# Causal attention with the distance bias and the mask added by TensorE in the scores' PSUM banks

## The chip, the cores and the metric

The kernel runs on one core of a Trainium2 chip. The metric is the device time of one execution in microseconds; a line of the profile such as L727 is a line of the kernel's source. TensorE (PE) multiplies, PEld is its loading of stationary operands, VectorE is DVE, ScalarE is ACT, GpSimd is POOL and SyncE is SP.

## The reference

The program is a two-layer decoder on x of 8 x 256 x 512 floats. Six blocks follow each other, each added to x: causal attention with a distance bias, a WKV recurrence, a linear layer on fp8-rounded values, banded attention, cross attention, and a routed mixture of experts. The change touches the first, for which the reference computes, on the layer-normed x:

```python
attn = jnp.einsum('bhqd,bhkd->bhqk', q, k) / math.sqrt(HEAD_DIM)
attn = attn + alibi_bias(seq_len, N_HEADS)[None] + causal_mask(seq_len)[None, None]
attn = jax.nn.softmax(attn, axis=-1)
y = jnp.einsum('bhqk,bhkd->bhqd', attn, v)
```

There are 16 heads of 32 channels and 256 positions. The bias of query i and key j is slope_h * (j - i) for j <= i, with slope_h = 2 ** (-8 / h) for h from 1 to 16; keys after the query get minus infinity. A softmax does not change when the same number is added to a whole row, so slope_h * (j - c) with any constant c gives the same probabilities.

## The kernel before

Each engine has its own instruction list, written out in order, and waits for the others through semaphores. Causal attention and the WKV recurrence share a stage: a loop over the 8 batch elements runs the attention of one batch together with the projections of the next and the recurrence of the one or two before. `Attention` (line 100) holds the plan. A unit is four heads of one tile of 128 queries; 8 units per batch, four of the first tile (t = 0, keys 0 to 127) and four of the second (t = 1, keys 0 to 255). Each of the 8 steps of a batch has a score group S(u), the turning T0 and T1 of the probabilities of the unit two steps earlier, the product V with the values of the unit three steps earlier, and other products ("q", "k", "v", "x", "turn", "proj", "wx", "wy") around them. These take turns in three shared PSUM work banks, from which ScalarE or VectorE copies; a product waits until its bank has been emptied.

TensorE's score group (`scores`, lines 712 to 731) multiplies the queries with the keys of four heads in fp32: one product of 512 columns for the first tile (L721), two for the second (L727). An fp32 product shows as two matmul records. The scores lie in two of four PSUM banks, by the parity of the unit. VectorE (`maxima`, lines 881 to 896) makes for each of the four heads slope * rel + scores, from PSUM into the SBUF tile SP (L890; rel holds j - i, and -1e33 where the key is later), waits for the last one, and takes the four row maxima from SP, negated (L896). ScalarE (`exponentials`, lines 832 to 840) reads SP, takes the exponentials with the negated maximum as bias and sums the rows (L837). TensorE turns the probabilities (L709) and multiplies with the values (L750); projections go through one helper (L673), other turnings through L679 and L791.

VectorE's order in a step is given by `order` (lines 963 to 987): its share of the attention work and its steps of the recurrence (`dve_wkv`, lines 578 to 636), among them reciprocals (L628), scans (L597, L615, L620) and products of 1024 elements (L624, L626). It empties work banks at L944 (T1), L948 (q), L954 (v), L937 and L911 (adding to x). ScalarE empties others: L824 (keys by head), L850 (T0), L854 and L856.

Before the stage VectorE prepares weights and the bf16 identity `ident_b`; TensorE turns weights (L1931). The banded stage, later, already adds a bf16 mask of 384 columns through `ident_b` in front of its scores (L1128). Cross attention takes its maxima from PSUM (L1685).

Of the kernel before, what the change touches and what calls it, by code (L numbers as in the profile page):

```python
# [15 lines left out]
BF16 = mybir.dt.bfloat16  # L16
I32 = mybir.dt.int32
U32 = mybir.dt.uint32
ALU = mybir.AluOpType
ACT = mybir.ActivationFunctionType  # L20
AX = mybir.AxisListType

P = 128
# [13 lines left out]
LN_EPS = 1e-5  # L37
FAR = -1.0e30
ROUND = 12582912.0
SLOPES = [2.0 ** (-8.0 / (h + 1)) for h in range(NH0)]  # L40


# [2 lines left out]
C_MUL = C_REL + T  # L45
C_ADD = C_MUL + WIDE
C_ROW = C_ADD + NBLK * WIDE
C_TRI = C_MUL + D
C_ONE = C_TRI + P
C_E8 = C_ONE + P  # L50
# [8 lines left out]
def constants():  # L59

    c = np.zeros((P, C_ALL), np.float32)
    p = np.arange(P)[:, None]
    c[:, C_ID:C_ID + P] = np.eye(P)
    rel = np.arange(T)[None, :] - (P + p)
    c[:, C_REL:C_REL + T] = np.where(rel <= 0, rel, -1.0e33)
    d = np.arange(WIDE)[None, :] - WIN - p % BLK
    inside = (d >= -WIN) & (d < WIN)
    c[:, C_MUL:C_MUL + WIDE] = np.where(inside, (WIN - np.abs(d) / 2.0) / WIN, 1.0)
    for b in range(NBLK):
        key = BLK * b - WIN + np.arange(WIDE)[None, :]  # L70
# [287 lines left out]
def decoder(nc, x_in, ctx_t, w_qkv0, w_o0, decay, first, w_ffn, w_qkv1, w_p1, b_p1, w_q, b_q, w_kv,  # L358
            b_k, b_v, w_p, b_p, w_gate, w0, w1, wo, consts_in, out):
    rows_dram = nc.dram_tensor("sorted_rows", (SLOT_TILES * P, ROW), F32).ap()  # L360
    with ExitStack() as ctx:
# [34 lines left out]
            return ap  # L396

        ident = cst[:, C_ID:C_ID + P]
        rel = cst[:, C_REL:C_REL + T]
        band_mul = cst[:, C_MUL:C_MUL + WIDE].rearrange("p (b k) -> p b k", b=1)  # L400
        band_add = cst[:, C_ADD:C_ADD + NBLK * WIDE]
        ones = cst[:, C_ONE:C_ONE + P]
# [20 lines left out]

        KH0 = area(W, 18432, KT_D, 4 * T).rearrange("p j (h k) -> p j h k", k=T)
        KH1 = area(W, 0, KT_D, 8 * T).rearrange("p j (h k) -> p j h k", k=T)
        SP = area(scr, 6656, 2, 4, T)
        PR = area(scr, 8704, 2, 4, T)
        PT = [area(scr, 10752 + 1024 * k, 2, 4, P) for k in range(2)]
        PTE = area(scr, 11776, 2, P, parts=4 * WIN)
# [252 lines left out]
        def pe_attention(pe, st, w_in, w_out):  # L682
# [29 lines left out]
            def scores(b, u):  # L712
                t, w, j, h0 = st.unit(u)
                k0, nk = st.keys(t)
                if t == 0 and h0 == 0:
                    copied(b, [("q", j)] if st.banded else [("q", j), ("k", j)])
                    if st.banded:
                        pe.wait_ge(st.keys_ready, b * KT_D + (j + 1))
                queries = QT[:, j, t * P:(t + 1) * P]
                if st.causal and t == 0:  # L720
                    last = pe.matmul(ps[:, 2 * (u % 2), :], queries, KH[:, j, 0:4, 0:P], start=True, stop=True)  # L721
                else:
                    for a in range(2):
                        h = h0 + 2 * a
                        keys = KH[:, j, h:h + 2, k0:k0 + nk]
                        o = ps[:, 2 * (u % 2) + a, 0:2 * nk]
                        last = pe.matmul(o, queries, keys, start=True, stop=not st.banded)  # L727
                        if st.banded:
                            last = pe.matmul(o, ident_b, outside[:, t, :, :].rearrange("p h k -> p (h k)"),
                                             start=False, stop=True)  # L730
                last.then_inc(st.scores_ready, 1)

            def values(b, u):
# [67 lines left out]
            def pass_on(kind, n, bank, use):  # L801
                if use > 0:
                    pe.wait_ge(st.free[bank], use)
                pe.sem_inc(st.full[bank], 1)

            st.run(pe, lambda b, i, step: step, work, pass_on)

        def consumer(eng, st):
# [19 lines left out]
        def act_attention(act, ch, st):  # L828
# [3 lines left out]
            def exponentials(b, u):  # L832
# [1 line left out]
                nk = st.keys(t)[1]  # L834
                act.wait_ge(st.negmax_ready, b * st.units + (u + 1))
                for h in range(4):
                    last = act.activation(PR[:, u % 2, h, 0:nk], SP[:, u % 2, h, 0:nk], ACT.Exp,  # L837
                                          bias=negmax[:, u % 2, h:h + 1],
                                          accum_out=rsum[:, t, 4 * w + h:4 * w + h + 1])
                last.then_inc(st.probs_ready, 1)  # L840
# [32 lines left out]
        def dve_attention(dve, ch, st):  # L873
            full, pass_on = consumer(dve, st)
            dve.sem_inc(st.on_ready, 1)

            def normalise_x(b):
                for t in range(TT):
# [2 lines left out]
            def maxima(b, u):  # L881
                t, w, j, h0 = st.unit(u)
                nk = st.keys(t)[1]
                dve.wait_ge(st.scores_ready, b * st.units + (u + 1))
                s = scores_at(st, u)
                sp = SP[:, u % 2, :, 0:nk]
                if st.causal:
                    bias = rel[:, P:T] if t == 0 else rel
                    for h in range(4):
                        last = dve.scalar_tensor_tensor(out=sp[:, h, :], in0=bias, scalar=SLOPES[4 * w + h],  # L890
                                                        in1=s[:, h // 2, h % 2, :], op0=ALU.mult, op1=ALU.add)
                    ch.done(last)
                else:
                    m = band_mul[:, t:t + 1, :].rearrange("p (a h) k -> p a h k", a=1).to_broadcast([P, 2, 2, nk])
                    ch.done(dve.tensor_tensor(sp.rearrange("p (a h) k -> p a h k", a=2), s, m, ALU.mult))
                dve.tensor_reduce(negmax[:, u % 2, :], sp, AX.X, ALU.max, negate=True).then_inc(st.negmax_ready, 1)  # L896

            def normalise_out(b, t):
                dve.wait_ge(st.pv_done, b * st.units + st.per_tile * (t + 1))
# [1834 lines left out]
```

## Time and profile before

| | |
|---|---|
| median of 3 runs | 2515.2 us (2511.77 to 2515.85) |
| the profiled execution | 2513.97 us, span 2512.1 us |
| TensorE busy in the span | 2161.2 us (86%) |
| VectorE | 1822.9 us (73%) |
| ScalarE | 1212.1 us (48%) |
| GpSimd | 674.7 us (27%) |
| causal attention, first to last score copy | 49.4 to 559.0 us |

The busy times are averages over six stages with different limits. The stage of the change takes about a quarter of the span, so it is read by itself, from windows of that stage and from the engines' order of time in it.

### The profile page before, as it was taken

How to read it: one execution, taken by the hardware profiler on the slowest of the kernel's cores; microseconds unless marked ns; L12 is line 12 of the kernel's file. 1: busy time of each engine (PE TensorE's matmuls, PEld its weight loads, DVE VectorE, ACT ScalarE, POOL GpSimd, SP SyncE). 2: the span in 40 equal slices, each digit the busy share in tenths (PEclk: the TensorE clock that was granted, in tenths of full speed). 3: DMA queues.
4: the chain of work that ended last, by engine and by line, in shares of the span. 5: the costliest groups of instructions: out<-in, count | busy, mean ns of one | idle time of the engine just before them, and what ended most of it. 6: DMA issues, size and time to landing. Idle time of an engine off the chain costs nothing.

```text
span 2512.1 us, 35151 instructions
## 1 busy us (share of the span) xinstructions
PE 2161.2 (86%) x11128; PEld 1689.2 (67%) x11128; DVE 1822.9 (73%) x2984; ACT 1212.1 (48%) x2230; POOL 674.7 (27%) x876
## 2 busy tenths in 40 slices
PE   4998988883578999999579999975399999999997
PEld 3666665552336878888448878864388888888885
DVE  4688888888763666666446766534399999999996
ACT  2454544441433334433224333211388888888884
POOL 1022211212432101000121211013335555555453
PEclk9999999985688999999889999755699999999998
DMA  5000000000600000000063333134313331333110
GB/s 215 1 1 9 8 8 8 8 9 9 265 0 13 13 12 15 15 12 16 12 110 81 85 82 83 29 133 179 113 43 130 144 137 54 126 144 121 62 42 8
DMA packets 85461, 160.60 MB, mean 64 GB/s; under 512 B 39482, under 2 KB 64314, under 8 KB 81152
## 3 DMA queue, kind: packets, MB, share of 16 engines
q1 hardware_dynamic: 68448, 113.75, 14.5%
q0 software_dynamic: 11312, 35.55, 4.0%
q10 hardware_dynamic: 5616, 10.23, 1.4%
q8 instruction: 46, 0.75, 0.1%
q14 instruction: 39, 0.32, 0.0%
HBM read 98.51 MB, written 33.18 MB: 52 GB/s over the span
## 4 chain that ended last, share of the span: by engine, by line
PE 64%; DVE 20%; issue 6%; POOL 4%; ACT 3%; DMA 1%; SPq 1%; DVEq 0%; ACTq 0%; POOLq 0%; PEldq 0%
PE ps L673 18%; PE ps L2378 8%; PE ps L2380 8%; PE ps L2379 8%; PE ps L1130 4%; PE ps L1449 3%; DVE scr L890 2%; PE ps L1152 2%; DVE small L523 2%; PE ps L1461 1%; DVE small L1685 1%; PE ps L2373 1%; POOL sorted_rows L2238 1%; PE ps L1141 1%; DVE small L896 1%
## 5 line engine op out<-in xcount | busy, mean ns | idle before, releaser
L2492 DVE TENSOR_TENSOR ring<-W,ring 128x1024 fp32r<-128x1024 f32 x390 | 468.8, 1251 | 30.3 <-ACT ring_last L2452 19.7
L2452 ACT CAST ring<-W 128x1024 fp32r x390 | 397.4, 1052 | 123.2 <-PE ps L2380 114.4
L673 PE MATMUL ps<-scr,W 128*128 128x256 f32 (+1 forms) x1408 | 339.6, 386 | 13.1 <-DVEq L1747 4.3
L673 PEld LDWEIGHTS ps<-scr,W 128*128 128x128 f32 (+1 forms) x1408 | 253.0, 189 | 62.6 <-issue 9.3
L673 PE MATMUL ps<-W,scr 128*128 128x512 f32 x512 | 247.0, 627 | 18.0 <-DVE scr L954 10.0
L2378 PE MATMUL ps<-ring,rows_turned 128*128 128x512 f32 x546 | 216.5, 397 | 6.4 <-DVE ring L2492 6.4
L536 POOL TENSOR_TENSOR small<-small 128x2 f32<-128x2 f32 x144 | 35.3, 245 | 669.5 <-DVE small L529 662.0
L2380 PE MATMUL ps<-ring,rows_turned 128*128 128x512 f32 x546 | 213.9, 392 | 0.0
L2379 PE MATMUL ps<-ring,rows_turned 128*128 128x512 f32 x546 | 213.8, 391 | 0.0
L837 ACT ACTIVATE scr<-scr,small 128x128 f32<-128x128 f32 (+1 forms) x256 | 113.3, 443 | 188.2 <-DVE small L896 188.1
L2536 POOL TENSOR_SCALAR scr<-scr,cst 128x512 f32<-128x512 f32 x38 | 138.6, 3648 | 196.7 <-ACT scr L2435 191.3
L673 PEld LDWEIGHTS ps<-W,scr 128*128 128x128 f32 x512 | 97.0, 199 | 128.0 <-issue 100.0
L1226 ACT COPY scr<-ps 128x512 f32<-128x512 f32 x64 | 37.5, 586 | 219.6 <-PE ps L1141 219.6
L1130 PEld LDWEIGHTS ps<-scr,W 128*128 128x128 f32 x1024 | 122.6, 192 | 3.3
L2378 PEld LDWEIGHTS ps<-ring,rows_turned 128*128 128x128 f32 x546 | 103.1, 189 | 27.7 <-issue 7.0
L1449 PE MATMUL ps<-W 128*128 128x33 f32 x768 | 120.7, 291 | 0.0
L1130 PE MATMUL ps<-scr,W 128*128 128x48 f32 x1024 | 120.4, 271 | 0.0
L2380 PEld LDWEIGHTS ps<-ring,rows_turned 128*128 128x128 f32 x546 | 102.9, 188 | 21.6
L2379 PEld LDWEIGHTS ps<-ring,rows_turned 128*128 128x128 f32 x546 | 103.0, 189 | 20.6
L1240 ACT ACTIVATE W<-ps,cst 128x256 f32<-128x256 f32 x256 | 96.9, 493 | 38.8 <-PE ps L673 38.8
L1449 PEld LDWEIGHTS ps<-W 128*128 128x128 f32 x768 | 113.6, 215 | 0.9 <-ACT W L1620 0.3
L750 PEld LDWEIGHTS ps<-scr 128*128 128x128 f32 x768 | 99.0, 200 | 19.0 <-issue 14.6
(291 smaller groups left out, 4699.7 us busy)
## 6 DMA issues: line engine op xcount, KB each, us to landing
W<-in_w SPq DMA_DIRECT2D x16, 2048.0 KB, 12.0
W<-in_wo SPq DMA_DIRECT2D x8, 2048.0 KB, 17.1
sorted_rows<-scr POOLq DMA_DIRECT2D x1, 10062.0 KB, 44.7
rowb<-sorted_rows ACTq DMA_DIRECT2D x39, 256.0 KB, 2.7
query_rows<-q_high SPq DMA_DIRECT2D x64, 128.0 KB, 3.0
key_rows<-k_high SPq DMA_DIRECT2D x64, 128.0 KB, 3.2
W<-in_w_qkv SPq DMA_DIRECT2D x2, 3072.0 KB, 12.4
W<-in_ctx_t SPq DMA_DIRECT2D x8, 512.0 KB, 3.7
```

Of the source, the lines that this page charges most:

```text
L673: last = pe.matmul(o, w(k), x(k), start=(k == 0), stop=(k == KT_D - 1))
L750: last = pe.matmul(ps[:, OB, c], PT[k][:, u % 2, h, :], V[:, k, c], start=(k == 0), stop=(k == len(st.blocks(t)) - 1))
L837: last = act.activation(PR[:, u % 2, h, 0:nk], SP[:, u % 2, h, 0:nk], ACT.Exp, bias=negmax[:, u % 2, h:h + 1], accum_out=rsum[:, t, 4 * w ...
L1130: last = pe.matmul(o[:, b * WIDE:(b + 1) * WIDE], QBD[:, g * NBLK + b, :, :].rearrange("p h q -> p (h q)"), bKT[:, j, BLK * b:BLK * b + WI ...
L1240: last = act.activation(QBD[:, (2 * n + h // 4) * NBLK:(2 * n + h // 4 + 1) * NBLK, h % 4, :], o[:, 0:T].rearrange("p (b q) -> p b q", b=N ...
L1449: last = pe.matmul(ps[:, 6 + j // 2, c:c + DH0 + 1], cPT[:, k, 4 * j + h, t * P:(t + 1) * P], cV[par][k][:, 4 * j + h, :], start=(k == 0), ...
L2378: pe.matmul(o, x[0], w[0], start=start, stop=False)
L2379: pe.matmul(o, x[1], w[0], start=False, stop=False)
L2380: return pe.matmul(o, x[0], w[1], start=False, stop=stop)
L2452: act.copy(ring[slot][:, 0, :], chunk_of_weights(off[c >= UPS], c)).then_inc(ex["chunk_high"], 1)
L2492: dve.tensor_tensor(ring[slot][:, 1, :], chunk_of_weights(off[c >= UPS], c), ring[slot][:, 0, :].bitcast(F32), ALU.subtract).then_inc(ex[" ...
L2536: ch.done(pool.tensor_scalar(YS, YS, gate_of[:, i:i + 1], None, ALU.mult))
```

## The change

The bias no longer goes through VectorE. Two small bf16 tables of three rows are made once: the key's distance from a fixed centre (`key_steps`, the same in each row) and the 16 slopes, split into three bf16 parts that add up to the fp32 slope (`slopes_b`). For each head, TensorE adds a product of a slope, repeated over the 128 queries, with the key distances to the scores' bank; then it adds FAR above the diagonal of the last 128 keys through `ident_b` and `later_b`. VectorE takes the maxima from PSUM in one instruction per unit, and ScalarE reads the scores from PSUM too. The tile SP is gone. TensorE waits once, at the start of the stage, for the tables.

```diff
+CENTRE = T - P // 2
-    rel = np.arange(T)[None, :] - (P + p)
-    c[:, C_REL:C_REL + T] = np.where(rel <= 0, rel, -1.0e33)
+    c[:, C_REL:C_REL + T] = np.arange(T) - CENTRE
+    left = np.array(SLOPES, np.float32)
+    for part in range(3):
+        c[part, C_SLOPE:C_SLOPE + NH0] = (left.view(np.uint32) & 0xFFFF0000).view(np.float32)
+        left = left - c[part, C_SLOPE:C_SLOPE + NH0]
...
-        SP = area(scr, 6656, 2, 4, T)
+        key_steps = area(scr, 6656, T, dt=BF16, parts=3)
+        slopes_b = area(scr, 6784, NH0, dt=BF16, parts=3)
+        later_b = area(scr, 6800, P, dt=BF16)
...
-                if st.causal and t == 0:
-                    last = pe.matmul(ps[:, 2 * (u % 2), :], queries, KH[:, j, 0:4, 0:P], start=True, stop=True)
-                else:
-                    for a in range(2):
-                        h = h0 + 2 * a
-                        keys = KH[:, j, h:h + 2, k0:k0 + nk]
-                        o = ps[:, 2 * (u % 2) + a, 0:2 * nk]
-                        last = pe.matmul(o, queries, keys, start=True, stop=not st.banded)
...
+                heads = 4 if t == 0 else 2
+                for a in range(4 // heads):
+                    o = ps[:, 2 * (u % 2) + a, :].rearrange("p (h k) -> p h k", h=heads)
+                    pe.matmul(o, queries, KH[:, j, heads * a:heads * (a + 1), 0:nk], start=True, stop=False)
+                    for h in range(heads):
+                        slope = slopes_b[:, 4 * w + heads * a + h:4 * w + heads * a + h + 1].to_broadcast([3, P])
+                        pe.matmul(o[:, h, :], slope, key_steps[:, T - nk:T], start=False, stop=False)
+                    last = pe.matmul(o[:, :, nk - P:nk], ident_b,
+                                     later_b.rearrange("p (o k) -> p o k", o=1).to_broadcast([P, heads, P]),
+                                     start=False, stop=True)
                 last.then_inc(st.scores_ready, 1)
...
+            pe.wait_ge(ident_ready, 2)
             st.run(pe, lambda b, i, step: step, work, pass_on)
...
-                    last = act.activation(PR[:, u % 2, h, 0:nk], SP[:, u % 2, h, 0:nk], ACT.Exp,
+                    last = act.activation(PR[:, u % 2, h, 0:nk], scores_at(st, u)[:, h // 2, h % 2, :], ACT.Exp,
...
             dve.sem_inc(st.on_ready, 1)
+            dve.tensor_copy(key_steps, cst[0:3, C_REL:C_REL + T])
+            dve.tensor_copy(slopes_b, cst[0:3, C_SLOPE:C_SLOPE + NH0])
+            dve.tensor_scalar(later_b, cst[:, C_TRI:C_TRI + P], FAR, None, ALU.mult).then_inc(ident_ready, 1)
...
-                s = scores_at(st, u)
-                sp = SP[:, u % 2, :, 0:nk]
-                if st.causal:
-                    bias = rel[:, P:T] if t == 0 else rel
-                    for h in range(4):
-                        last = dve.scalar_tensor_tensor(out=sp[:, h, :], in0=bias, scalar=SLOPES[4 * w + h],
-                                                        in1=s[:, h // 2, h % 2, :], op0=ALU.mult, op1=ALU.add)
-                    ch.done(last)
...
-                dve.tensor_reduce(negmax[:, u % 2, :], sp, AX.X, ALU.max, negate=True).then_inc(st.negmax_ready, 1)
+                dve.tensor_reduce(negmax[:, u % 2, :].rearrange("p (a h) -> p a h", a=2), scores_at(st, u), AX.X, ALU.max,
+                                  negate=True).then_inc(st.negmax_ready, 1)
```

## Rows read from the trace of the kernel before

**Rows 1.** Windows: length, busy us (count) by engine, granted clock, DMA, GB/s.

```profile
48.00:124.70 76.70, 71.38 (x337) 48.76 (x336) 51.28 (x112) 38.10 (x134) 4.65 (x24) 1.00 0.00 1
124.70:191.70 67.00, 62.47 (x311) 43.28 (x309) 53.48 (x110) 32.97 (x101) 13.61 (x27) 1.00 0.00 1
191.70:258.80 67.10, 59.25 (x298) 41.38 (x297) 57.85 (x110) 31.93 (x98) 13.60 (x27) 1.00 0.03 8
258.80:327.60 68.80, 62.14 (x298) 43.04 (x298) 58.00 (x111) 32.00 (x99) 13.61 (x27) 0.95 0.03 8
...
463.40:529.30 65.90, 60.19 (x296) 42.42 (x296) 55.45 (x103) 31.36 (x97) 9.02 (x15) 0.97 0.03 8
529.30:566.00 36.70, 25.50 (x108) 17.44 (x107) 30.73 (x55) 14.62 (x43) 3.53 (x13) 0.72 0.05 15
```

**Rows 2.** VectorE in order of time: start, duration, instruction, shapes, count.

```profile
191.71 1.42 DVE L890 SCALAR_TENSOR_TENSOR scr<-cst,ps 128x256 f32<-128x256 f32 x4
193.16 1.22 DVE L896 TENSOR_REDUCE small<-scr 128x4 f32<-128x1024 f32 x1
...
229.52 0.87 DVE L890 SCALAR_TENSOR_TENSOR scr<-cst,ps 128x128 f32<-128x128 f32 x4
230.43 0.69 DVE L896 TENSOR_REDUCE small<-scr 128x4 f32<-128x512 f32 x1
```

**Rows 3.** TensorE in order of time; in brackets the idle before it, and who ended it.

```profile
57.78 3.70 PE L673 MATMUL ps<-W,scr 128*128 128x512 f32 x8 [1.86 <-ACT W L824]
90.45 1.06 PE L709 MATMUL ps<-cst,scr 128*128 128x128 f32 x8 [0.70 <-DVEq L816]
...
202.11 0.65 PE L679 MATMUL ps<-cst,scr 128*128 128x128 f32 x4 [0.96 <-DVE scr L948]
204.52 0.63 PE L709 MATMUL ps<-cst,scr 128*128 128x128 f32 x4 [1.31 <-ACT W L854]
219.23 0.66 PE L791 MATMUL ps<-cst,W 128*128 128x128 f32 x4 [1.38 <-DVE scr L944]
247.71 3.70 PE L673 MATMUL ps<-W,scr 128*128 128x512 f32 x8 [2.00 <-DVE scr L954]
```

**Rows 4.** TensorE's bf16 products in later stages, and the load's min/median/max ns.

```profile
871.84 0.33 PE L1128 MATMUL ps<-scr 128*128 128x384 bf16 x1
872.00 1.88 PE L1130 MATMUL ps<-scr,W 128*128 128x48 f32 x16
...
1324.98 0.61 PE L679 MATMUL ps<-scr 128*128 128x128 bf16 x8
...
L1128 PEld LDWEIGHTS ps<-scr x64: 97/98/100, 784.5 to 1208.4; 128*128 128x128 bf16 x64
```

**Rows 5.** Instructions of single lines: ns min/median/max; the last, by form, busy and mean.

```profile
L1685 DVE TENSOR_REDUCE small<-ps x64: 1214/1225/1226, 1289.7 to 1616.1; 128x4 f32<-128x1024 f32 x64
L1240 ACT ACTIVATE W<-ps,cst x256: 467/492/526, 767.6 to 1182.2; 128x256 f32<-128x256 f32 x128
L837 ACT ACTIVATE scr<-scr,small 128x256 f32<-128x256 f32 x128 | 63.5, 497 | 109.9 <-DVE small L896 109.8
```

**Rows 6.** Windows of 4 us, columns as in rows 1.

```profile
288.00:292.00 4.00, 4.00 (x11) 2.31 (x11) 3.77 (x7) 1.36 (x5) 0.00 (x0) 0.57 0.46 131
...
476.00:480.00 4.00, 3.78 (x13) 3.28 (x14) 0.77 (x2) 1.05 (x3) 0.00 (x0) 0.60 0.00 0
...
536.00:540.00 4.00, 1.97 (x8) 1.57 (x8) 3.90 (x8) 1.20 (x5) 0.00 (x0) 0.50 0.01 2
```

**Rows 7.** The last batch's second tile, TensorE and VectorE in order of time.

```profile
542.37 3.62 PE L727 MATMUL ps<-W,scr 128*128 128x512 f32 x4
546.03 1.41 DVE L890 SCALAR_TENSOR_TENSOR scr<-cst,ps 128x256 f32<-128x256 f32 x4 [2.72 <-PE ps L727]
```

**Rows 8.** The chain that ended last, in order of time: start, duration, what.

```profile
21.79 3.64 PE ps L1931 x16
26.39 1.30 DVE small L523 x2
```

More of the change, by code:

```diff
@@ L47 @@
 C_ROW = C_ADD + NBLK * WIDE
+C_SLOPE = C_ROW + P // DH1
 C_TRI = C_MUL + D
@@ L398, in decoder @@
         ident = cst[:, C_ID:C_ID + P]
-        rel = cst[:, C_REL:C_REL + T]
         band_mul = cst[:, C_MUL:C_MUL + WIDE].rearrange("p (b k) -> p b k", b=1)
@@ L719, in scores @@
                 queries = QT[:, j, t * P:(t + 1) * P]
-                if st.causal and t == 0:
-                    last = pe.matmul(ps[:, 2 * (u % 2), :], queries, KH[:, j, 0:4, 0:P], start=True, stop=True)
-                else:
-                    for a in range(2):
-                        h = h0 + 2 * a
-                        keys = KH[:, j, h:h + 2, k0:k0 + nk]
-                        o = ps[:, 2 * (u % 2) + a, 0:2 * nk]
-                        last = pe.matmul(o, queries, keys, start=True, stop=not st.banded)
-                        if st.banded:
-                            last = pe.matmul(o, ident_b, outside[:, t, :, :].rearrange("p h k -> p (h k)"),
-                                             start=False, stop=True)
+                heads = 4 if t == 0 else 2
[8 more added lines that the diff above has]
+                                     start=False, stop=True)
                 last.then_inc(st.scores_ready, 1)
@@ L884, in maxima @@
                 dve.wait_ge(st.scores_ready, b * st.units + (u + 1))
-                s = scores_at(st, u)
-                sp = SP[:, u % 2, :, 0:nk]
-                if st.causal:
-                    bias = rel[:, P:T] if t == 0 else rel
-                    for h in range(4):
-                        last = dve.scalar_tensor_tensor(out=sp[:, h, :], in0=bias, scalar=SLOPES[4 * w + h],
-                                                        in1=s[:, h // 2, h % 2, :], op0=ALU.mult, op1=ALU.add)
-                    ch.done(last)
-                else:
-                    m = band_mul[:, t:t + 1, :].rearrange("p (a h) k -> p a h k", a=1).to_broadcast([P, 2, 2, nk])
-                    ch.done(dve.tensor_tensor(sp.rearrange("p (a h) k -> p a h k", a=2), s, m, ALU.mult))
-                dve.tensor_reduce(negmax[:, u % 2, :], sp, AX.X, ALU.max, negate=True).then_inc(st.negmax_ready, 1)
+                dve.tensor_reduce(negmax[:, u % 2, :].rearrange("p (a h) -> p a h", a=2), scores_at(st, u), AX.X, ALU.max,
+                                  negate=True).then_inc(st.negmax_ready, 1)
             def normalise_out(b, t):
```

## The prediction

> **What bounds the kernel now.** I read the windows of busy time first, because the change touches one stage only. Causal attention runs from 48 to 566 us, and I cut that stretch where the units of the second query tile begin, one cut per batch [rows 1]. The reader is to see there that TensorE is busy for 71.4 of 76.7 us in the first window, that in a later one (191.7 to 258.8) TensorE has 59.3 and VectorE 57.9 of 67.1 us, and that in the last (529.3 to 566) VectorE leads, 30.7 against 25.5 of 36.7. No engine is full, so the second view was VectorE's order of time in the 67.1 us batch: a unit of the second tile costs it four biased copies, 1.42 us, and then the maximum, 1.22 us; a unit of the first tile 0.87 and 0.69 us [rows 2]. The third view was TensorE's own order of time in that batch, with what ended each idle stretch [rows 3]. The nine idle stretches add up to 67.1 - 59.25 = 7.85 us, and the longest are ended by VectorE emptying a bank late: 2.0 us before the second half of the values (line 673, after line 954), 1.38 us before line 791 (after line 944), 0.96 us before line 679 (after line 948). The 1.31 us before line 709 are ended by ScalarE's line 854, whose exponentials waited for VectorE's maximum. In each case VectorE is not waiting itself; it works through its list in order. So the batch is TensorE's work plus gaps that VectorE's list makes.
>
> **What is removed.** Per batch there are four units of each tile. VectorE drops 4 x (1.42 + 0.02) + 4 x (0.87 + 0.02) = 9.3 us (the 0.02 is the pause before the maximum, read from the starts: 191.71 + 1.42 to 193.16) [rows 2]. Its load falls from 57.9 to about 48.6 us per batch.
>
> **What is added.** TensorE gets, for a first-tile unit, four slope products of 128 columns and one mask product of 512; for a second-tile unit, four slope products of 256 columns and two mask products of 256. All are bf16. The price is that of the mask product of the banded stage: 384 columns start at 871.84 and its successor starts at 872.00, so 0.16 us, 0.417 ns a column [rows 4]. A first-tile unit then costs (512 + 512) x 0.417 = 0.43 us more, a second-tile one (1024 + 512) x 0.417 = 0.64 us, a batch 4 x 0.43 + 4 x 0.64 = 4.3 us, all eight 34 us. No row has a stationary of three partitions with the same column repeated, so the price is bounded. The low end is the columns, 4.3 us. The high end is that nothing hides the weight loads: a bf16 load takes 98 ns, and 44 of them add 4.3 us, 8.6 us in all. Half of the loads hidden would be 6.4 us. I take 4.3, because eight bf16 transposes of 128 columns, each with its own load, take 0.61 us together, which leaves no room for an uncovered load [rows 4].
>
> **What is moved.** The maximum now reads PSUM, and so do the exponentials. VectorE's maximum of 128x1024 in cross attention reads PSUM in 1225 ns against 1220 to 1222 here, and ScalarE's activation of 128x256 from PSUM takes 492 ns against 497 from SBUF [rows 2, 5]. I cost both at nothing, between -10 and +10 ns each.
> The Trainium skill's page "VectorE: DVE Perf Modes" (section "Rules for kernel authors") says to copy matmul output to SBUF first when many operations are to read it, which speaks against reading the scores twice. By the fixed costs of its section "The TRN2 errata" (120 against 58 cycles for VectorE, 172 against 224 for ScalarE) I estimate 64 maxima at +65 ns, 4 us on VectorE, and 256 exponentials at -43 ns, 11 us less on ScalarE; the two rows just named contradict both, and I go by them.
>
> A score bank is now held until the exponentials are done and not only until the biased copy is. This adds no wait: TensorE writes unit u+2 into that bank only after it has turned unit u's probabilities, for which it already waits for unit u's exponentials. The three small copies that VectorE makes at the start of the stage fall between 21.79 and 26.39 us, where the chain lies on TensorE's turning of the weights (line 1931) and VectorE starts line 523 only after it [rows 8]; without that cover they cost at most three maxima of 512 elements, 3 x 0.69 = 2.1 us. TensorE's new wait for them stands before an input that it waits for anyway.
>
> **The sum, by windows [rows 1].** After the change VectorE has spare time, so I let TensorE's order run and ask where it still waits. Removing a gap also removes about 0.15 us of drain that the busy figure holds, so nine gaps put TensorE's pure work at 59.25 - 9 x 0.15 = 57.9 us. Going through the order by hand with VectorE's shorter list, the gaps at lines 673, 679 and 709 shrink to 0 to 0.3 us each, and those of PSUM's shared work banks (lines 709 and 791 of the seventh step) stay at 0.3 to 0.6 us: about 2.8 us with drain. A batch becomes 57.9 + 4.3 + 2.8 = 65.0 us at most; with the gaps at their low ends, 2.2, it is 64.4, and I take 64.7.
> - 191.7 to 258.8 and its twin 396.35 to 463.4 (67.05): -2.4 each.
> - 258.8 to 327.6 and its twin 327.6 to 396.35 (68.75): these hold stretches of half clock (granted 0.57 in 288 to 292, and so on to 0.60 in 476 to 480; four such, at 288, 316, 384 and 476, of which two lie in the first of these windows, one in the second and one in the next) [rows 6]. Each follows a gap of TensorE; the windows with them are 1.7 us longer than those without. Where the gaps go I expect the clock to stay up: -2.4 - 1.7 = -4.1 each.
> - 463.4 to 529.3: 60.19 - 1.7 - 1.0 + 4.3 + 2.8 = 64.6 in place of 65.9: -1.3.
> - 124.7 to 191.7: 62.47 less 0.9 of drain, plus 4.3, plus 1 of gaps = 66.9: 0.
> - 48 to 124.7: eight first-tile and four second-tile units, 8 x 0.43 + 4 x 0.64 = +6.0, and its gaps are mostly ScalarE's, as the 1.86 before 57.78; one of VectorE's, 0.70, goes [rows 3]: +5.4.
> - 529.3 to 566: VectorE's list is the path. Four copies of 1.43 go, -5.7; of the added products one unit's stand on the path at half clock, as the chain shows (line 727's two products, four records, take 3.62 us there), 2 x 0.64 = 1.3, and some 0.3 of the others: -4.1 [rows 7].
> Sum: 5.4 + 0 - 2.4 - 2.4 - 4.1 - 4.1 - 1.3 - 4.1 = -13.0 us. The profiled execution took 2513.97, so 2501.0; the median of the runs, 2515.2, stands 1.2 above it, so I forecast 2502. What is late next is TensorE itself.
>
> **Rivals.**
> 1. The clock does not come back: the remaining gaps still drop it. For it speaks that the drops do not follow every gap (191.7 to 258.8 has the same nine gaps and none) [rows 1, 6], so they may have another trigger. Without the 3 x 1.7 us: -8, 2507.
> 2. ScalarE takes VectorE's place: the exponentials stand behind the copy of a key tile on ScalarE, and the gaps stay at 5 us, not 2.8. For it speaks that the 1.86 us gap at 57.78 and the 1.31 us one at 204.52 are ended by ScalarE already [rows 3]; against it that ScalarE is busy for only 31.9 of 67.1 us [rows 1]. 2.2 x 6 = 13 more: 2515, no change.
> 3. Slower: the weight loads of the 44 added products per batch are not covered. They come in runs where every product has a new stationary. At 98 ns each [rows 4] that is 4.3 us per batch, 34 us over the stage, and the time is 2502 + 34 = 2536. It decides from about 37 ns uncovered per load (13 us over 352 loads): below that the change still gains, above it loses. Against it stand the eight transposes in 0.61 us.
> The Trainium skill's page "TensorE: Matmul & The Clock Gate" (section "The mechanism") says that a weight load overlaps a running matmul only when the two use different row groups; here all use the first rows. By that rule rival 3 holds; the trace has weight loads of 98 ns under products paced at 56 ns in the same rows, which is against it, so the rival keeps a small chance.
> 4. More gain: with TensorE busier the half clock that begins with 536 to 540 [rows 6] goes too. Line 727's 3.62 us [rows 7] would then take 1.88, and the added 1.3 us there 0.65; with the turnings ahead of them, about 3 us, 2499.
>
> **Chances.** Forecast 0.46, rival 1 0.16, rival 2 0.20, rival 3 (in part or whole) 0.14, rival 4 0.04. A measurement can tell 0.2%, 5 us, from no change: the forecast and rivals 1 and 4 are faster by more (0.66), rival 2 is the same (0.20), rival 3 slower (0.14). The forecast's own range is 2496 to 2507 (0.8 us of gap more or less in each of seven windows); rival 4's, as wide, begins at 2494; with rivals 1, 2 and 4, and with rival 3 as far as half of the loads (2502 + 17 = 2519), it is 2494 to 2520; rival 3's full price is left out.
>
> **What would show it.** The maxima's line has 64 operations of 1.22 and 0.69 us from PSUM and the biased copies are gone; a second-tile unit's score group lasts 2.36 us from first start to the next group's, a first-tile one 1.3; VectorE falls to about 48.6 us in a batch and TensorE's idle to under 3 us; batches come at 65 us with a granted clock of 1.00. The sum is wrong if the slope products start more than 56 ns (128 columns) or 109 ns (256) apart, if TensorE's idle per batch stays above 5 us, or if ScalarE's line 837 stops waiting for the maximum and becomes what TensorE waits for.

## The result and the profile after

The changed kernel takes 2505.54 us (median of six runs, 2504.78 to 2508.92), the kernel before 2513.48 in the same call (2508.58 to 2515.85). The ratio is 0.9973, with an interval of 0.9962 to 0.9984: faster by about 0.27%, 8 us by the medians. The forecast of 2502 stands 3.5 us below, and the range holds the time. The profiled execution of the changed kernel is the longest of its six, 2508.92 us with a span of 2506.8; against the profiled execution of before (2513.97) that is -5.05 us. The working below compares these two, as the forecast did, so it has to explain 5 us where 13 were expected.

The windows of the changed kernel, cut some 2 us before TensorE begins the units of the second tile, columns as in [rows 1]. The starts differ from those of before because the stage runs on another schedule now.

```profile
48.00:129.00 81.00, 79.39 (x396) 50.64 (x395) 38.80 (x64) 36.20 (x134) 4.64 (x24) 1.00 0.00 1
129.00:194.00 65.00, 64.22 (x334) 42.52 (x333) 42.75 (x71) 30.79 (x98) 13.59 (x27) 1.00 0.00 1
194.00:259.85 65.85, 64.79 (x341) 43.23 (x340) 49.65 (x77) 30.73 (x98) 13.57 (x27) 1.00 0.03 9
...
523.40:561.00 37.60, 32.53 (x151) 18.99 (x149) 27.88 (x45) 14.81 (x44) 3.69 (x13) 0.82 0.05 15
```

TensorE is now busy for 64.79 of 65.85 us in a batch, where [rows 1] had 59.25 of 67.1; VectorE fell from 57.85 to 49.65. The idle time of TensorE went from 7.85 to 1.06 us, and yet a batch is only 1.2 us shorter: TensorE's own work grew by 5.5.

TensorE in order of time, the same kernel: start, duration, instruction, shapes, count, and in brackets the idle time before it and who ended it. Two score banks of a second-tile unit, the three idle stretches that are left in this batch, and one first-tile unit.

```profile
202.46 1.02 PE L729 MATMUL ps<-W,scr 128*128 128x512 f32 x2
203.42 0.39 PE L732 MATMUL ps<-scr 3*128 3x256 bf16 x2
203.74 0.28 PE L733 MATMUL ps<-scr 128*128 128x256 bf16 x1
203.86 1.02 PE L729 MATMUL ps<-W,scr 128*128 128x512 f32 x2
204.82 0.39 PE L732 MATMUL ps<-scr 3*128 3x256 bf16 x2
205.13 0.28 PE L733 MATMUL ps<-scr 128*128 128x256 bf16 x1
205.25 1.89 PE L679 MATMUL ps<-scr,W 128*128 128x256 f32 x8
...
210.36 0.65 PE L685 MATMUL ps<-cst,scr 128*128 128x128 f32 x4 [0.15 <-DVE scr L947]
...
222.30 0.63 PE L715 MATMUL ps<-cst,scr 128*128 128x128 f32 x4 [0.61 <-DVEq L937]
...
226.46 0.66 PE L796 MATMUL ps<-cst,W 128*128 128x128 f32 x4 [0.30 <-DVE scr L943]
...
233.05 1.02 PE L729 MATMUL ps<-W,scr 128*128 128x512 f32 x2
234.00 0.39 PE L732 MATMUL ps<-scr 3*128 3x128 bf16 x4
234.33 0.39 PE L733 MATMUL ps<-scr 128*128 128x512 bf16 x1
234.55 1.89 PE L679 MATMUL ps<-scr,W 128*128 128x256 f32 x8
```

Read the starts, not the durations (they overlap). From 202.46 to 205.25 a second-tile unit's scores take 2.79 us, where 2.36 were forecast; from 233.05 to 234.55 a first-tile unit's take 1.50, where 1.30 were. The idle stretches answer [rows 3]: 0.96, 1.31, 1.38 and 2.00 us there; 0.15, 0.61 and 0.30 are all that is left.

The lines of the maxima and of the exponentials, by form: busy us, mean ns of one, idle time before and who ended most of it.

```profile
L894 DVE TENSOR_REDUCE small<-ps 128x4 f32<-128x1024 f32 x32 | 39.2, 1224 | 46.0 <-PE ps L733 45.3
L894 DVE TENSOR_REDUCE small<-ps 128x4 f32<-128x512 f32 x32 | 21.7, 679 | 20.2 <-PE ps L733 20.2
...
L843 ACT ACTIVATE scr<-ps,small 128x256 f32<-128x256 f32 x128 | 58.9, 472 | 71.5 <-DVE small L894 71.3
```

The biased copies of [rows 2] are gone. VectorE now waits for TensorE ahead of the long maxima, 45.3 us over the stage. In the chain that ended last TensorE has 75% of the span in the changed kernel, and 64% in the kernel before.

### The profile page after: what moved, and what is told of

It is laid out like the page before. It is cut to its first block, busy times and chain, and to the rows that moved or that the text cites. A ratio compares the mean times of both kernels' runs of the same rounds, so it can differ in the third digit from the quotient of the medians.

```text
span 2506.8 us, 35603 instructions
## 1 busy us (share of the span) xinstructions
PE 2196.1 (88%) x11480; PEld 1695.8 (68%) x11480; DVE 1754.1 (70%) x2731; ACT 1202.0 (48%) x2230; POOL 666.8 (27%) x876
## 4 chain that ended last, share of the span: by engine, by line
PE 75%; DVE 11%; POOL 5%; issue 4%; ACT 3%; DMA 1%; SPq 1%; DVEq 0%; ACTq 0%; POOLq 0%; PEldq 0%
PE ps L679 22%; PE ps L2377 8%; PE ps L2379 8%; PE ps L2378 8%; PE ps L1129 4%; PE ps L1448 3%; PE ps L755 3%; PE ps L729 3%; PE ps L1151 2%; PE ps L1460 1%; DVE small L1684 1%; PE ps L715 1%; PE ps L2372 1%; PE ps L685 1%; POOL sorted_rows L2237 1%
## 5 line engine op out<-in xcount | busy, mean ns | idle before, releaser
L679 PE MATMUL ps<-W,scr 128*128 128x512 f32 x512 | 241.4, 615 | 5.1 <-DVEq L1746 2.1
L843 ACT ACTIVATE scr<-ps,small 128x128 f32<-128x128 f32 (+1 forms) x256 | 104.1, 419 | 122.1 <-DVE small L894 122.0
L2537 POOL TENSOR_TENSOR cst<-cst,scr 128x512 f32<-128x512 f32 x38 | 107.0, 2817 | 10.7 <-DMA cst<-out_x,cst 7.9
```

The source lines that it names most:

```text
L679: last = pe.matmul(o, w(k), x(k), start=(k == 0), stop=(k == KT_D - 1))
L843: last = act.activation(PR[:, u % 2, h, 0:nk], scores_at(st, u)[:, h // 2, h % 2, :], ACT.Exp, bias=negmax[:, u % 2, h:h + 1], accum_out=r ...
L2537: ch.done(pool.tensor_tensor(XR, XR, YS, ALU.add))
```

## The experiments

The question is why 13 us became 5 to 8. The trace already says where: the added products cost more than 4.3 us a batch, and the gaps shrank further than I had allowed. The theory for the first part is that the stationary of three partitions is what costs; the reason put down before the run is that its load is not covered by the product before it. The rivals are that every new stationary costs a little, as rival 3 of the prediction has it, and that the step from an fp32 product to a bf16 one does.

**The slopes on 128 partitions.** Slope and key operands get 128 partitions, 125 of them zero.

```diff
-        key_steps = area(scr, 6656, T, dt=BF16, parts=3)
-        slopes_b = area(scr, 6784, NH0, dt=BF16, parts=3)
+        key_steps = area(scr, 6656, T, dt=BF16)
+        slopes_b = area(scr, 6784, NH0, dt=BF16)
...
-                        slope = slopes_b[:, 4 * w + heads * a + h:4 * w + heads * a + h + 1].to_broadcast([3, P])
+                        slope = slopes_b[:, 4 * w + heads * a + h:4 * w + heads * a + h + 1].to_broadcast([P, P])
```

> The slope products with a stationary of 128 partitions, 125 of them zero, in place of three; everything else as in the changed kernel. There a second-tile score group takes 2.79 us and a first-tile one 1.50 us, against 2.36 and 1.30 forecast from the columns. Theory A (the three-partition stationary is what costs, since its load is not covered by the product before it): the groups fall to 2.36 and 1.30 us, a batch from 65.87 to about 63.5 us, and the time to some 2488 us. Theory B (many stationaries one after the other cost this, whatever their partitions) and theory C (the step from an fp32 product to a bf16 one costs it): groups and time stay, 2505 us.

Measured: 2492.75 us (2492.52 to 2498.11), ratio to the kernel before 0.9920 [0.9906, 0.9933]. TensorE in order of time, the same unit:

```profile
196.75 1.02 PE L729 MATMUL ps<-W,scr 128*128 128x512 f32 x2
197.61 0.38 PE L732 MATMUL ps<-scr 128*128 128x256 bf16 x2
197.83 0.27 PE L733 MATMUL ps<-scr 128*128 128x256 bf16 x1
197.94 1.02 PE L729 MATMUL ps<-W,scr 128*128 128x512 f32 x2
...
199.12 0.38 PE L679 MATMUL ps<-scr,W 128*128 128x256 f32 x1
```

The unit takes 2.37 us (196.75 to 199.12), the forecast's 2.36. Against the rows of the changed kernel, the step from line 729 to 732 fell from 0.96 to 0.86 us and that from 732 to 733 from 0.32 to 0.22. So 0.1 us is lost on entering the slope products and 0.1 on leaving them, 0.2 a bank, and no more whether there are two or four of them. There are as many products and loads as before; only their height changed (of the stationary and of the moving operand, which share it), so both rivals fall. The reason put down for the theory does not fit, since the loss does not grow with the number of loads: it comes where the height changes. The time lies 4.8 us above the 2488 expected. The profiled execution has three batches with a stretch of half clock, 65.49 us each, where a batch without one takes 63.79; these are 5.1 us.

**One slope product for a whole bank.** The heads' slopes stand at partitions 0, 32, 64 and 96 of one stationary, and the key distances of each head stand in its own rows, so that one product of 512 columns replaces two or four.

```diff
-                    for h in range(heads):
-                        slope = slopes_b[:, 4 * w + heads * a + h:4 * w + heads * a + h + 1].to_broadcast([3, P])
-                        pe.matmul(o[:, h, :], slope, key_steps[:, T - nk:T], start=False, stop=False)
+                    pe.matmul(o, slopes_b[:, w:w + 1].to_broadcast([P, P]), steps0 if t == 0 else steps1[:, a, :, :],
+                              start=False, stop=False)
```

> One slope product of 512 columns per bank, with the four heads' slopes in partitions 0, 32, 64 and 96 onward and a moving table that is zero for the other heads, in place of two or four narrow ones: the same columns, 12 slope loads per batch and not 32. Theories A and B both expect groups near 2.36 and 1.30 us, a batch of about 63.5 us and 2488 us. Theory C expects one loss of 0.1 us per bank to stay: groups of 2.56 and 1.40 us, a batch of 64.6 us and about 2497 us.

Measured: 2490.95 us (2485.40 to 2493.50), ratio 0.9907 [0.9891, 0.9922]. In the order of time and in the window of a batch:

```profile
196.80 1.02 PE L732 MATMUL ps<-W,scr 128*128 128x512 f32 x2
197.66 0.38 PE L733 MATMUL ps<-scr 128*128 128x512 bf16 x1
...
199.17 1.89 PE L682 MATMUL ps<-scr,W 128*128 128x256 f32 x8
```

```profile
196.80:260.55 63.75, 62.27 (x322) 43.55 (x321) 49.77 (x78) 30.79 (x99) 13.42 (x27) 1.00 0.03 9
```

The unit takes 2.37 us again, with one slope load per bank in place of two. At 128 partitions the number of loads makes no difference here: a batch without half clock takes 63.75 us, 63.79 in the kernel above, and the intervals overlap. A batch is 2.1 us shorter than the changed kernel's 65.85.

**The slopes on 32 partitions.** The same edit as the first with `parts=32` and `to_broadcast([32, P])`, 29 rows zero: is it the odd number three, or that the stationary is not of full height?

> The slope products with 32 partitions, 29 of them zero, in place of three; all else as in the changed kernel. It asks what of the three-partition stationary costs. If any stationary smaller than the array loses its cover, the groups stay at 2.79 and 1.50 us and the time at 2505 us. If it is the number three (less than one group of 32 rows), the groups fall to 2.37 and 1.30 us as with 128 partitions, and the time to 2492 us.

Measured: 2506.78 us (2501.11 to 2513.87 in ten runs), ratio 0.9972 [0.9961, 0.9982], the changed kernel's time. In the order of time:

```profile
197.59 1.02 PE L729 MATMUL ps<-W,scr 128*128 128x512 f32 x2
198.55 0.39 PE L732 MATMUL ps<-scr 32*128 32x256 bf16 x2
198.87 0.28 PE L733 MATMUL ps<-scr 128*128 128x256 bf16 x1
```

The steps are 0.96 and 0.32 us, as with three partitions. So it is not the number three. Heights between 32 and 128 were not tried, and what in TensorE makes the change dear is not shown by these runs.

**The added products alone.** TensorE adds bias and mask, and VectorE still makes its biased copies into SBUF, from which maxima and exponentials are read (the bias is added twice).

```diff
+                sp = SP[:, u % 2, :, 0:nk]
...
+                        last = dve.scalar_tensor_tensor(out=sp[:, h, :], in0=bias, scalar=SLOPES[4 * w + h],
+                                                        in1=s[:, h // 2, h % 2, :], op0=ALU.mult, op1=ALU.add)
```

> TensorE adds bias and mask as in the changed kernel, but VectorE still makes its four biased copies per unit into SBUF and ScalarE reads those; the bias is thus applied twice and VectorE's own mask is left out. The theory (TensorE's work plus gaps that VectorE's list makes is the length of a batch) expects the added 6.8 us per batch to land on the path but for what the gaps take up: 69 to 72 us per batch, 2525 to 2550 us. The rival (the old gaps were slack that takes up added products) expects 67 to 68 us per batch and at most 2518 us.

Measured: 2533.08 us (2525.82 to 2535.91), ratio 1.0068 [1.0049, 1.0088]. A batch by its window:

```profile
200.31:269.09 68.78, 65.94 (x343) 43.16 (x342) 58.03 (x110) 31.87 (x99) 13.60 (x27) 1.00 0.03 8
```

TensorE's work grew by 6.7 us a batch (65.94 against 59.25 in [rows 1]) and the batch by 1.7 only (68.78 against 67.1): the idle time went from 7.85 to 2.84. The old gaps absorbed most of the new work without any relief of VectorE. An earlier batch shows the other side: from 68.67 to 134.33 us (67.76 to 126.77 before) the idle time was 2.74 us and stays 2.69, and the batch grows by 6.65. The 19 us hold the clock as well: in the two batches of 68.8 us, where the kernel before has half clock, this execution has none, and they stay at 68.7.

**The relief alone.** No bias and no mask, neither on TensorE nor on VectorE; maxima and exponentials read PSUM as in the changed kernel.

```diff
-                    for h in range(heads):
-                        slope = slopes_b[:, 4 * w + heads * a + h:4 * w + heads * a + h + 1].to_broadcast([3, P])
...
-                    last = pe.matmul(o[:, :, nk - P:nk], ident_b,
...
+                    last = pe.matmul(ps[:, 2 * (u % 2), :], queries, KH[:, j, 0:4, 0:P], start=True, stop=True)
```

> VectorE and ScalarE read the scores from PSUM as in the changed kernel, and TensorE adds neither bias nor mask: both are left out of the computation. The theory expects TensorE's bare order with gaps of 1 to 2 us, 59 to 60 us per batch, and about 2465 us. The rival (other waits, ScalarE's above all, take VectorE's place) expects 62 to 65 us per batch and 2480 to 2500 us.

Measured: 2470.50 us (2469.42 to 2471.63), ratio 0.9826 [0.9811, 0.9841]. The window of a batch, and the gaps in its order of time:

```profile
197.92:258.04 60.12, 57.98 (x298) 41.62 (x297) 47.62 (x77) 30.78 (x98) 14.39 (x27) 1.00 0.03 9
```

```profile
205.63 0.63 PE L715 MATMUL ps<-cst,scr 128*128 128x128 f32 x4 [0.61 <-DVEq L938]
209.78 0.66 PE L797 MATMUL ps<-cst,W 128*128 128x128 f32 x4 [1.37 <-DVE scr L944]
...
254.87 0.66 PE L685 MATMUL ps<-cst,scr 128*128 128x128 f32 x4 [0.16 <-DVE scr L948]
```

TensorE's work without the added products is 57.98 us a batch here, with the drain of three gaps in it (the forecast had 57.9 without). Against the kernel before (2514.45 in this call) the two halves alone are +19 and -44 us, together -25; the whole change is -8. They do not add, because both use the same gaps: either the relief takes them away or the new products fill them. The clock, which differs between executions, is in these numbers too. The difference between the changed kernel and this one, 35 us (2505.5 - 2470.5), is what the products cost once VectorE is out of the way; as rows they come to 32 x (2.79 - 1.72) + 32 x (1.50 - 0.86) = 55 us (1.72 and 0.86 being two and one of the score products at 0.86), so 20 are hidden. The traces show most of them. In a batch at full clock the products make 5.75 us (65.87 against 60.12) and not 6.8, because this kernel has 2.14 us of gaps where the changed one has 1.06. Three of this kernel's batches hold half clock (61.75, 61.74 and 63.43 us in place of 60.12, 6.6 together) and none of the changed kernel's do. And the first four first-tile units delay nothing: the first second-tile scores start at 67.32 us here and at 67.35 there.

**First-tile units back on VectorE.** With the merged slopes for the second tile; for the first tile VectorE makes biased copies of 128 columns as before, with the mask in a table.

```diff
+                    if t == 0:
+                        last = pe.matmul(o, queries, KH[:, j, heads * a:heads * (a + 1), 0:nk], start=True, stop=True)
+                        continue
...
+                if t == 0:
+                    sp = BIASED[:, u % 2, :, :]
```

> The merged slope product for second-tile units only; first-tile units go back to VectorE's four biased copies, from a table of 128 columns made once. TensorE loses 4 x 0.43 us per batch, VectorE gains 4 x 0.89 us. Theory (a batch is TensorE's work plus gaps, and VectorE has some 16 us to spare): a batch falls from 63.75 to 62.0 us and the time by some 10 to 14 us against the merged kernel, 2478 us. Rival (VectorE's list makes gaps again as soon as it is loaded): gaps take the 1.7 us back, 63.5 to 65 us per batch, 2490 us or more.

Measured: 2488.47 us (2484.27 to 2493.82), ratio 0.9899 [0.9884, 0.9915], no more than the merged slopes alone, as the rival had it. TensorE's work fell to 61.09 us a batch, but the batch takes 64.73. The order of time of TensorE and then of VectorE shows the place:

```profile
247.26 3.70 PE L684 MATMUL ps<-W,scr 128*128 128x512 f32 x8 [2.01 <-DVE scr L974]
```

```profile
243.59 2.80 DVE L637 TENSOR_TENSOR W<-W 128x1024 f32<-128x1024 f32 x1
246.51 0.69 DVE L974 COPY scr<-ps 128x512 f32<-128x512 f32 x1
...
502.68 1.21 DVE L637 TENSOR_TENSOR W<-W 128x1024 f32<-128x1024 f32 x1
```

```profile
243.13 2.17 POOL L661 TENSOR_TENSOR W<-W 128x1024 f32<-128x1024 f32 x1
```

The 2 us gap of [rows 3] is back, and its cause stands one row above the copy: the denominators' second step of 128x1024, 2.80 us, is ahead of it in VectorE's list. The step is that long beside GpSimd's product of 1024 elements, the last row above: it ends 1.09 us after that product. At 502.68, with GpSimd's product done 2 us earlier, the same step takes 1.21 us and TensorE has no gap there. The kernel before shows the same, 2.79 us at 244.05 and 1.22 at 516.38. That speaks for two causes together, the list's order and GpSimd's product at that time; moving the latter was not tried.

**Second-tile units back on VectorE.** The mirror image: TensorE adds for the first tile, VectorE for the second.

```diff
+                    if t == 1:
+                        last = pe.matmul(o, queries, KH[:, j, heads * a:heads * (a + 1), 0:nk], start=True, stop=True)
+                        continue
```

> The mirror: first-tile units by TensorE with the merged product, second-tile units by VectorE's biased copies. TensorE loses 4 x 0.64 = 2.6 us per batch, VectorE gains 4 x 1.44 = 5.8 us. In the second-tile steps VectorE carries the recurrence's exponents and copies the work banks late already (0.71 us before the turning back of the recurrence's output). Theory: these gaps come back to the 5 us that the kernel before has there, so a batch stays at 64 to 65 us and the time at 2490 to 2500 us. Rival (spare time is spare time wherever it lies): 61.5 us per batch, 2473 us.

Measured: 2504.34 us (2502.20 to 2508.54), ratio 0.9969 [0.9957, 0.9981]. The batch takes 65.76 us and the time is 4 us above the range expected. Three of seven gaps that are back in the batch, together 5.24 us:

```profile
201.94 0.65 PE L689 MATMUL ps<-cst,scr 128*128 128x128 f32 x4 [0.95 <-DVE scr L968]
204.35 0.63 PE L719 MATMUL ps<-cst,scr 128*128 128x128 f32 x4 [1.32 <-ACT W L867]
...
219.07 0.66 PE L802 MATMUL ps<-cst,W 128*128 128x128 f32 x4 [1.37 <-DVE scr L964]
```

They are those of [rows 3] to within 0.01 us. So the second tile's copies, 1.42 us each time, bring the gaps of the batch's first half, and the first tile's, 0.87 us, the 2.0 us one of its second half. ScalarE's gap of 1.31 is VectorE's in disguise: it is here with VectorE's copies and absent without them.

**The order of VectorE's list.** If the order of the list is enough to make that 2.0 us gap, moving that step (`den`, 1) behind the copy removes it, with no work taken away. From the kernel with the first tile on VectorE:

```diff
-                             2: ((), [("den", 0, -2)], [("den", 1, -2)], ()),
+                             2: ((), [("den", 0, -2)], (), [("den", 1, -2)]),
```

> The kernel with first-tile units on VectorE and merged slope products for the second tile, in which a 2.01 us gap of TensorE ahead of the second half of the values is ended by VectorE's copy of the first half; VectorE's second step of the denominator (one product of 1024 elements, 2.8 us) is moved from ahead of that copy to behind it. If the gap is made by VectorE's order alone, it falls to 0.3 us or less, a batch from 64.7 to about 62.7 us and the time from 2488 to 2474 us. If VectorE is short of time and not only out of order, the gap moves to the next wait (the turning of the output, the reciprocals) and the time stays within 4 us of 2488.

Measured: 2480.52 us (2479.58 to 2483.29), ratio 0.9872 [0.9847, 0.9896]. VectorE and the window of a batch:

```profile
304.15 0.68 DVE L974 COPY scr<-ps 128x512 f32<-128x512 f32 x1
304.75 2.19 DVE L637 TENSOR_TENSOR W<-W 128x1024 f32<-128x1024 f32 x1
```

```profile
251.88:314.28 62.40, 60.80 (x314) 42.67 (x313) 51.99 (x94) 31.30 (x99) 13.61 (x27) 1.00 0.03 8
```

The copy comes first, the 2 us gap is absent, and the batch falls from 64.73 to 62.40 us. By the medians that is 8 us, where 14 were expected: the gap stands in five of the eight batches of the kernel above (1.44 to 2.01 us, 9.3 together). The two ratios' intervals overlap a little, so the traces carry this verdict more than the times do. The moved step takes 2.19 us in place of 2.80.

**A second step of the list moved.** The next gap, 0.72 us before line 803, ends with a copy behind scans of exponents; one scan goes from step 6 to step 7.

```diff
-                             6: ((), [("exponents", 0, -1)], (), [("exponents", 1, -1), ("exponents", 2, -1)]),
-                             7: ([("exponents", 3, -1)], [("limits", 0, -1)], [("limits", 1, -1)], ())}
+                             6: ((), [("exponents", 0, -1)], (), [("exponents", 1, -1)]),
+                             7: ([("exponents", 2, -1), ("exponents", 3, -1)], [("limits", 0, -1)], [("limits", 1, -1)], ())}
```

> The last kernel, and the third scan of exponents moved from the end of the sixth step to the seventh, behind VectorE's copy of the turned probabilities, for which TensorE waits 0.72 us each batch. By the order theory that gap goes too: 62.0 us per batch, some 5 us less than the last kernel, 2469 us. Against it: the maximum of the seventh step then comes 1.65 us later and its exponentials with it; if these are needed sooner than the copy, the gap moves to the turning of the last unit and nothing is won.

Measured: 2479.47 us (2476.64 to 2481.53), ratio 0.9861 [0.9836, 0.9886], not told apart from the one above. The gap only moved, to the other side of the scan:

```profile
288.19 1.99 PE L684 MATMUL ps<-scr,W 128*128 128x256 f32 x8 [0.73 <-DVEq L932]
```

These last two beat the changed kernel by about 25 us and the kernel before by about 34.

**The changed kernel once more**, with nothing edited, to see whether the granted clock is a property of the kernel.

> The changed kernel unaltered, on the same chip as the three others. 2505 us by both theories; it shows whether half-clock stretches come in its batches in another execution (the first one had none), as they did with the 128-partition stationary.

Measured: 2505.37 us (2502.15 to 2508.99), ratio 0.9968 [0.9956, 0.9979]. Two windows of 6 us of this execution:

```profile
226.00:232.00 6.00, 5.71 (x27) 3.68 (x27) 5.27 (x9) 2.62 (x9) 0.00 (x0) 0.77 0.30 87
358.00:364.00 6.00, 5.70 (x30) 3.51 (x30) 5.67 (x10) 1.18 (x5) 0.00 (x0) 0.86 0.30 87
```

The execution profiled first has 1.00 in every batch up to 523 us. The same instructions thus ran with two stretches of lower clock once and with none the other time. The two batches with a stretch take 67.56 and 67.57 us, the others 65.87. The time is 3.5 us less all the same: from the first mask product of the banded stage to the end, the same code in both, this execution takes 1723.4 us and the one profiled first 1727.6.

## Why the prediction was right, and where not

The sign and the main mechanism held: VectorE's biased copies made TensorE's gaps, and without them TensorE itself is late. The size, -13 us, did not: the profiled executions give -5.05. The table takes the stage from one start of a batch's second-tile scores on TensorE to the next (126.77, 189.32, 256.44, 325.20, 393.95, 461.03, 526.68 and the stage's end at 565.90 before; 131.66, 196.20, 262.09, 327.96, 393.83, 459.70, 525.14 and 560.89 after). The first two of the forecast's windows were cut at another point of the batch, so they stand together.

| windows | forecast us | measured us |
|---|---|---|
| first two | +5.4 | +6.9 |
| 191.7 to 258.8 | -2.4 | -1.2 |
| 258.8 to 327.6 | -4.1 | -2.9 |
| 327.6 to 396.35 | -4.1 | -2.9 |
| 396.35 to 463.4 | -2.4 | -1.2 |
| 463.4 to 529.3 | -1.3 | -0.2 |
| end | -4.1 | -3.5 |
| sum | -13.0 | -5.0 |

The forecast's terms for the first window, 6.0 less 0.7, make 5.3 and not the 5.4 that it adds up. The five middle windows all miss by the same 1.1 to 1.2 us, which is one term too small and two too large.

**The step that failed is the price of the added products:** "I take 4.3, because eight bf16 transposes of 128 columns, each with its own load, take 0.61 us together, which leaves no room for an uncovered load" [rows 4]. Those transposes, and the banded mask product, all have stationaries of 128 partitions. The slope products have three. Measured, a batch pays 4 x (2.79 - 1.72) + 4 x (1.50 - 0.86) = 6.8 us: 0.2 for each of its 12 banks above the columns' price. The text gave the bounds 4.3 and 8.6, and 6.8 lies between them; the reason for the low end was carried over from rows that do not have the feature in question. With 128 partitions the price is 4 x (2.37 - 1.72) + 4 x (1.30 - 0.86) = 4.4 us, so the columns' price was right for what the rows showed.

**The gaps and TensorE's bare work were sized too large, the other way.** The working had 57.9 us of bare work, 4.3 of added products and 2.5 of gaps with drain, 64.7. The working names no row for its drain of 0.15 us a gap. The relief alone gives one: 59.25 us of busy time with nine gaps and 57.98 with three make 0.21 a gap and 57.35 of bare work. The changed kernel then has 57.35 + 6.8 + 1.7 (1.06 of idle and three drains) = 65.85, the measured batch. So 2.5 us too little stand against 0.8 and 0.55 too much, which leaves the table's 1.15. In the first two windows I had let ScalarE's gaps stand; TensorE's idle there, 5.3 and 4.5 us in [rows 1], fell to 1.6 and 0.8. Their 28 banks at 0.2 us more are 5.6 us, of which the table shows 1.5.

**What the number owes to the clock.** Of the forecast's 13 us, 3 x 1.7 = 5.1 were stretches of half clock that should not come back. In the execution of the table they did not, and the two windows of 68.8 us became 65.87 like the others. In the other execution of the changed kernel two came, and its last batch's second tile starts at 528.62 us, later than the 526.68 before. Without the 5.1 us that the forecast put on the clock, the table's 5.0 are gone: in this pair of executions the relief and the dearer products about cancel. So the mechanism's own part was forecast at 8 us and is not shown by this pair, and that the time came out inside the range is partly luck. The medians do differ by 8 us, but how many stretches each of those executions had is not on record.

**Right, with their rows.** The maximum from PSUM: 1224 ns, as [rows 5] with 1225 had it, and 679 for the short one. The 65 ns more that were estimated from the Trainium skill's page "VectorE: DVE Perf Modes" (section "The TRN2 errata") are not in the trace. VectorE in a batch: 49.65 us, forecast 48.6. The exponentials from PSUM take 472 ns where [rows 5] has 497 from SBUF, and the read of the accumulator behind each went from 187 to 203 ns: -25 and +16, more than the 10 allowed, with next to nothing left of the sum. The three copies at the start cost nothing: the batch statistics that [rows 8] shows at 26.39 start at 26.35 now.

**The end of the stage.** Forecast -4.1, measured -3.5; of the 0.6, the rows give 0.1 and the rest was not traced. TensorE and then VectorE in order of time, the changed kernel:

```profile
538.54 1.91 PE L729 MATMUL ps<-W,scr 128*128 128x512 f32 x2
540.38 0.60 PE L732 MATMUL ps<-scr 3*128 3x256 bf16 x2
540.91 0.39 PE L733 MATMUL ps<-scr 128*128 128x256 bf16 x1
541.10 1.91 PE L729 MATMUL ps<-W,scr 128*128 128x512 f32 x2
```

```profile
543.91 1.23 DVE L894 TENSOR_REDUCE small<-ps 128x4 f32<-128x1024 f32 x1 [4.44 <-PE ps L733]
```

At half clock a bank costs 2.56 us (538.54 to 541.10), of which 0.72 are added products; 2 x 0.72 = 1.4 us, 0.1 more than the forecast's 1.3. VectorE, which led here in [rows 7] with a pause of 2.72 us, now waits 4.44.

**The rivals.** Rival 3 held in part: 2.5 us over 44 loads is 57 ns per load, above the 37 from which it was to be slower, yet the kernel got faster. Its threshold took the rest of the sum as given, and the gaps it left out gave part back. It was also described by the wrong unit, since the price is per change of height and not per load (the two-product and the four-product bank lose the same). Rival 2 is wrong: with VectorE's copies gone, ScalarE ends no gap in the middle batches. Rival 4 is wrong: the last window below still has the half clock, though it ends sooner (0.75 granted in 548 to 552, where the kernel before has 0.50).

```profile
288.00:292.00 4.00, 3.83 (x18) 1.76 (x18) 3.56 (x7) 1.38 (x3) 0.00 (x0) 1.00 0.00 0
476.00:480.00 4.00, 4.00 (x17) 1.93 (x16) 0.80 (x3) 1.45 (x4) 0.00 (x0) 1.00 0.00 0
536.00:540.00 4.00, 2.34 (x6) 1.25 (x6) 2.12 (x3) 2.48 (x9) 0.00 (x0) 0.54 0.00 0
```

Rival 1 stays open. In the execution profiled first the stretches of [rows 6] at 288 and 476 are at 1.00, as the forecast had it ("Where the gaps go I expect the clock to stay up"); in another execution of the same kernel two came, and they came in the kernel with 128 partitions too, whose gaps are nearly as short (1.48 us a batch). What triggers one is not settled by these runs; that the gaps trigger them was argued and is not shown.

On weight loads the Trainium skill's page "TensorE: Matmul & The Clock Gate" (section "The mechanism") says that a load overlaps a running matmul only when their row groups differ. Slopes of 128 partitions, whose loads and products use all rows, start every 109 ns (197.61 to 197.83 for two) and lose nothing, while a stationary of 3 or 32 partitions beside one of 128 loses 0.1 us at each change. So the trace does not agree with that sentence for operands of full height. The same section also lets a load go ahead of running products when it targets a background weight buffer; no run here shows which buffer a load went to.

## What to carry to other kernels

When work moves to another engine, price it with rows that have its own shape, the height of the stationary included: here zero rows up to 128 partitions were worth some 13 us, more than the whole change. Where an engine's list makes gaps on another, added work and relief draw on the same gaps, so don't add their prices; run the list once with each. And before taking work from an engine, look at what stands right ahead of the instruction that the other one waits for: moving one step in the list took away a gap of 1.4 to 2 us in five batches, and no other gap came in its place. Count the stretches of lower clock before you compare two executions: here one of them (1.7 us) outweighs the 1.2 us that a batch gained.

## What the runs showed of the hardware

- A run of bf16 products with a stationary of 3 or 32 partitions between products of 128 costs about 0.1 us on entering and 0.1 on leaving (0.96 and 0.32 us against 0.86 and 0.22), whether there are two or four products in the run. Heights between 32 and 128 were not tried.
- ScalarE's exponential of 128x256 is 25 ns faster from PSUM than from SBUF (472 against 497), and reading its accumulator then takes 16 ns longer (203 against 187). VectorE's maximum takes the same time from either (1224 against 1220 to 1222).
- The same program ran its batches with no stretch of lower clock in one execution and with two in another; a batch with one took 1.7 us more (67.56 against 65.87).
- VectorE's sum of two SBUF operands of 128x1024 took 1.21 us alone and 2.80 us beside a GpSimd product of the same size, ending 1.09 us after it (243.59 and 502.68 us in the run with the first tile on VectorE).
